# Fewer mask columns in the windowed scores, a row-wise last expert, and more filler products round expert 0's transposes

## The diff under test

1. In `scores_q` the 16 score products come first, and the first of each group of queries starts the bank. The mask is added behind them, on the outer two of the three thirds (32 columns each) of each group's keys; for the very first 32 queries one product of 32 columns adds the middle third as well. The mask's four products of 384 columns become four of 256 and one of 32.
2. For the last expert the down product gives rows: the hidden units are the stationary side and w2 the moving one (256 columns), 24 products for each of three tiles of slots, in the order 2 (64 rows), 0, 1, each in a bank of its own. The copy by ScalarE and the transposes back are left out for it; VectorE weighs and adds each tile as it comes, and GpSimd stores it.
3. The unread products ahead of expert 0's transposes become 13 instead of 8, and 5 more stand behind the transposes.

```diff
                         r = s1_bank(b, h)
-                        for a in range(P // QB):
-                            mm(r[QB * a:QB * a + QB, 0:NT * SEEN], ident_b[:, QB * a:QB * a + QB], mask_q[:, :, :], start=True, stop=False,
-                               skip_group_check=True)
                         for w in range(S // QB):
                             t, a = divmod(w, P // QB)
-                            last = mm(r[QB * a:QB * a + QB, t * SEEN:(t + 1) * SEEN], q_st[p][0:KS_ROWS, h, w * QB:(w + 1) * QB],
-                                      k_st[p][0:KS_ROWS, h * S + w * QB:h * S + w * QB + SEEN], start=False, stop=(w == S // QB - 1),
-                                      skip_group_check=True)
+                            mm(r[QB * a:QB * a + QB, t * SEEN:(t + 1) * SEEN], q_st[p][0:KS_ROWS, h, w * QB:(w + 1) * QB],
+                               k_st[p][0:KS_ROWS, h * S + w * QB:h * S + w * QB + SEEN], start=(t == 0), stop=False,
+                               skip_group_check=True)
+
+                        def thirds(ap):
+                            return ap.rearrange("p (t c j) -> p t c j", t=NT, c=SEEN // QB)
+
+                        mm(r[0:QB, QB:2 * QB], ident_b[:, 0:QB], mask_q[:, 0, QB:2 * QB], start=False, stop=False, skip_group_check=True)
+                        for a in range(P // QB):
+                            last = mm(thirds(r[QB * a:QB * a + QB, 0:NT * SEEN])[:, :, 0:3:2, :], ident_b[:, QB * a:QB * a + QB],
+                                      thirds(mask_q[:, :, :].rearrange("p t j -> p (t j)"))[:, :, 0:3:2, :], start=False,
+                                      stop=(a == P // QB - 1), skip_group_check=True)
                         last.then_inc(s1_full.sem, 1)
...
+            LAST_ORDER, LASTY, last_down_full = [2, 0, 1], [YA[0], YA[1], XT[0]], sem("last_down_full")
...
+                    def last_down(p, e):
+
+                        pe.wait_ge(w2_split.sem, w2_split.at(e, 4))
+                        pe.wait_ge(yt_ready.sem, yt_ready.at(e - 1, KD))
+                        for i in LAST_ORDER:
+                            for m in range(MH):
+                                if i == LAST_ORDER[0]:
+                                    pe.wait_ge(h_split.sem, h_split.at(e, m + 1))
+                                c = slice(i * P, i * P + SR[i])
+                                for n, (h_, w) in enumerate(((h_h, w2_h), (h_l, w2_h), (h_h, w2_l))):
+                                    last = mm(LASTY[i][0:SR[i], 0:D], h_[:, m, c], w[p][:, m, :], start=(m == 0 and n == 0), stop=(m == MH - 1 and n == 2))
+                            last.then_inc(last_down_full, 1)
...
+                        if kind == "last":
+                            last_down(p, e)
+                            return
...
-                    for _ in range(8):
-                        mm(YA[0][:, 0:P], ident[:, :], ident[:, :], start=True, stop=True)
+                    def keep_busy(n):
+
+                        for _ in range(n):
+                            mm(YA[0][:, 0:P], ident[:, :], ident[:, :], start=True, stop=True)
+
+                    keep_busy(13)
                     transpose_rows(0, 0, 0)
+                    keep_busy(5)
                     expert_steps(pe, run)
-                    rows_out(E - 1, E - 1, MH)
...
-                        for k in range(KD):
+                        for k in range(KD) if kind != "last" else ():
                             act.wait_ge(down_full.sem, down_full.at(e, k + 1))
...
+                    def weigh_last(p, e):
+                        dve.wait_ge(gb_in[p].sem, gb_in[p].at(E // 2 - 1, 3))
+                        for k, i in enumerate(LAST_ORDER):
+                            n = SR[i]
+                            dve.wait_ge(last_down_full, k + 1)
+                            v.scalar_tensor_tensor(y_s[p][0:n, i, :], LASTY[i][0:n, 0:D], res[p][0:n, i, ROW_P - D:ROW_P - D + 1], gb[p][0:n, i, :],
+                                                   ALU.mult, ALU.mult).then_inc(y_weighed.sem, 1)
+                            dve.wait_ge(y_weighed.sem, y_weighed.at(e, k + 1))
+                            v.tensor_tensor(y_s[p][0:n, i, :], y_s[p][0:n, i, :], res[p][0:n, i, 0:D], ALU.add).then_inc(last_added, 1)
...
-                    for i in range(3):
-                        pool.wait_ge(last_added, i + 1)
-                        g.tensor_tensor(turn2[:, 3 + i:4 + i], blank_row[:, :], blank_row[:, :], ALU.add)
+                    for k, i in enumerate(LAST_ORDER):
+                        pool.wait_ge(last_added, k + 1)
+                        g.tensor_tensor(turn2[:, 3 + k:4 + k], blank_row[:, :], blank_row[:, :], ALU.add)
                         store_rows(E - 1, 1, i)
```

More of the change, by code:

```diff
@@ L1707, in token_indices, with weigh @@
                                         ).then_inc(token_ready.sem, 1)
-                    def weigh(j, p, e, last=False):
+                    def weigh_last(p, e):
[7 more added lines that the diff above has]
+                            v.tensor_tensor(y_s[p][0:n, i, :], y_s[p][0:n, i, :], res[p][0:n, i, 0:D], ALU.add).then_inc(last_added, 1)
+                    def weigh(j, p, e):
                         dve.wait_ge(ytr_full.sem, ytr_full.at(e, 1))
@@ L1716, in weigh @@
                                                    ALU.mult, ALU.mult).then_inc(y_weighed.sem, 1)
-                            if last:
-                                dve.wait_ge(y_weighed.sem, y_weighed.at(e, i + 1))
-                                v.tensor_tensor(y_s[p][0:n, i, :], y_s[p][0:n, i, :], res[p][0:n, i, 0:D], ALU.add).then_inc(last_added, 1)
                     for i in range(2):
@@ L1727, in _ @@
                     expert_steps(dve, run)
-                    weigh(E // 2 - 1, 1, E - 1, last=True)
+                    weigh_last(1, E - 1)
                 @block.gpsimd
```

## The computation

```python
# attention, 16 heads of 16, window of 64 keys, for each of 8 batches of 512 rows of 256
i = jnp.arange(W)[:, None]
j = jnp.arange(2 * W)[None, :]
base = (j > i) & (j <= i + W)
blk0 = (jnp.arange(nb) > 0)[:, None, None] | (j >= W)[None, :, :]
mask = base[None, :, :] & blk0
sc = jnp.einsum('bhnid,bhnjd->bhnij', Qb, Kw) / np.sqrt(D)
sc = jnp.where(mask[None, None], sc, -jnp.inf)
p = jax.nn.softmax(sc, axis=-1)
...
# mixture of experts: 16 experts, 320 slots each, hidden 1024, on all 4096 rows
h = jax.nn.relu(jnp.einsum('ecd,edh->ech', dispatch, w1))
expert_out = jnp.einsum('ech,ehd->ecd', h, w2)
ans = jnp.einsum('tec,ecd->td', combine_weights, expert_out)
...
x = x + gb * ans
```

## The kernel as it stood

| | before |
|---|---|
| time, median of 3 runs | 746.55 us (742.73 to 748.03) |
| the profiled execution | 749.56 us, span 747.8 us |
| granted TensorE clock, mean | 0.951 |
| TensorE busy | 676.6 us, 90% |
| VectorE busy | 534.6 us, 71% |
| ScalarE busy | 413.4 us, 55% |
| GpSimd busy | 349.4 us, 47% |
| mask products of the scores by query (L637) | x512, 47.0 us busy, idle before them 18.1 us |
| `take_max` (L1076) | x128, 66.4 us busy |

### Profiler output for the unedited kernel

How to read it: one execution, slowest core, us unless ns; L and a number is a source line. 1 busy time by engine, 2 the same in 40 slices (tenths; PEclk the granted TensorE clock), 3 DMA queues, 4 the chain that set the end, 5 groups by cost and what they waited for, 6 DMA issues and landing times. The chain is left out here.

```text
span 747.8 us, 22799 instructions
## 1 busy us (share of the span) xinstructions
PE 676.6 (90%) x9058; PEld 580.7 (78%) x9058; DVE 534.6 (71%) x1464; ACT 413.4 (55%) x864; POOL 349.4 (47%) x365
## 2 busy tenths in 40 slices
PE   7789889899999898999987888799999999999995
PEld 6557668677777686777775765499999999999994
DVE  6767658988889889888785556457776577775662
ACT  3326657666667676666674561255664565654550
POOL 5303104446344354454443341235677666776656
PEclk8858999999999999999999789889999999999998
DMA  7934995856165263571543433475666666676411
GB/s 203 248 89 125 270 213 164 238 168 181 60 178 142 88 184 95 165 196 49 151 142 113 142 127 120 137 258 167 206 208 227 209 216 219 193 242 196 132 48 45
DMA packets 99051, 122.57 MB, mean 164 GB/s; under 512 B 8973, under 2 KB 87912, under 8 KB 98962
## 3 DMA queue, kind: packets, MB, share of 16 engines
q1 hardware_dynamic: 79186, 92.88, 42.2%
q0 software_dynamic: 6656, 17.89, 6.4%
q10 hardware_dynamic: 13120, 10.55, 5.5%
HBM read 64.31 MB, written 28.45 MB: 124 GB/s over the span
## 5 line engine op out<-in xcount | busy, mean ns | idle before, releaser
L868 ACT ACTIVATE p_t<-bank 128x512 f32<-128x512 f32 x128 | 76.2, 596 | 78.3 <-PE bank L674 78.1
L1682 DVE SCALAR_TENSOR_TENSOR h_l<-bank,h_h 128x320 fp32r<-128x320 f32 x128 | 62.3, 487 | 74.1 <-ACT h_h L1643 69.6
L1255 POOL TENSOR_TENSOR parts<-rest,parts 128x512 bf16<-128x512 f32 x32 | 37.3, 1164 | 98.1 <-DVE parts L930 98.1
L1564 PE MATMUL bank<-h_h,w_h 128*128 128x320 f32 x256 | 80.5, 314 | 1.9 <-DVE h_l L1682 0.7
L1564 PE MATMUL bank<-xt_h,w_h 128*128 128x320 f32 x256 | 80.6, 315 | 1.4 <-DVE xt_l L1677 1.4
L1564 PE MATMUL bank<-xt_h,w_l 128*128 128x320 f32 x256 | 80.3, 314 | 0.0
L1564 PE MATMUL bank<-xt_l,w_h 128*128 128x320 f32 x256 | 80.2, 313 | 0.0
L1564 PE MATMUL bank<-h_l,w_h 128*128 128x320 f32 x256 | 79.1, 309 | 0.0
L1564 PE MATMUL bank<-h_h,w_l 128*128 128x320 f32 x256 | 79.1, 309 | 0.0
L1076 DVE TENSOR_REDUCE nmx<-bank 128x4 f32<-128x384 f32 x128 | 66.4, 548 | 13.9 <-PE bank L641 13.4
L832 ACT ACTIVATE bank<-mask_k 128x512 f32<-128x512 bf16 x126 | 75.6, 600 | 0.7
(11 more groups left out here) (260 smaller groups left out, 1915.0 us busy)
## 6 DMA issues: line engine op xcount, KB each, us to landing
q_stack_or_weights<-in_L_ffn_w SPq DMA_DIRECT2D x32, 1024.0 KB, 7.4
q_stack_or_weights<-parts SPq DMA_DIRECT2D x96, 128.0 KB
expert_in<-zero ACTq DMA_DIRECT2D x20, 515.0 KB
k_stack_or_last_rows<-parts SPq DMA_DIRECT2D x48, 128.0 KB, 2.4
k_stack<-parts SPq DMA_DIRECT2D x48, 128.0 KB, 2.4
residual<-expert_in SPq DMA_DIRECT2D x16, 259.0 KB
xin<-in_L_attn_x SPq DMA_DIRECT2D x8, 512.0 KB, 6.1
xg<-expert_in SPq DMA_DIRECT2D x16, 256.0 KB
```

The source lines that it names most:

```text
L868: nc.scalar.activation(p_t[slot % NPT][:, :], S2[slot % 2][:, :], ACT.Exp).then_inc(exp_ready.sem, 1)
L1255: g.tensor_tensor(parts[m][:, 2, :], rest[m % 2][:, :], parts[m][:, 1, :], ALU.subtract).then_inc(p3_ready.sem, 1)
L1564: last = mm(dst, l, r, start=(n == 0), stop=(n == len(terms) - 1))
L1682: v.scalar_tensor_tensor(h_l[:, m, :], UP[m % NU][:, 0:CAP], 0.0, h_h[:, m, :].bitcast(F32), ALU.max, ALU.subtract).then_inc(h_split.sem, 1)
```

## Forecast, written ahead of the run

The prediction took TensorE to bound all three places, with VectorE close behind in attention. Gains of 3.3 us (mask), 2.0 (expert 0) and 1.3 (tail) sum to 6.6: 746.55 - 6.6 = 740.0 us, range 736.0 to 745.0.

## On the chip

New time over old: 1.0047, so close to no change.

| | before | after |
|---|---|---|
| time, median of 20 runs each | 746.24 us (741.33 to 748.87) | 748.66 us (745.11 to 755.08) |
| the profiled execution | 749.56 us, span 747.8 us | 746.99 us, span 745.2 us |
| ratio of times | | 1.0047, 95% interval 1.0028 to 1.0067 |

The changed kernel is slower by about half a per cent, where 740.0 us was predicted. The two profiled executions stand the other way round: before's was longer than any of its 20 timed runs, after's was among the shorter ones of its own. So the two traces show the durations of pieces, but the size of the loss has to come from timed runs. A run more than 1.5% above the fastest of its kernel counts as slow and is left out of the ratios, not of the medians; here that is one run of six of the kernel without a mask, at 762.50 us.

The account below looks back on a forecast made before the run.

Parts of the forecast that it names:

- TensorE bounds attention, so somewhat over half of 5.8 us counts: Attention's mask: 0.045 us less for each of 128 heads, 5.8 us of TensorE's queue, part becoming waiting; 3.3 us gained.
- The granted clock might fall in attention: Attention: lighter queue lets clock fall to 0.50, six microseconds in each of eight batches, some 760 us; slower by over 1%: 0.04.
- The added unread products keep the clock up and bring 2.0 us: Expert 0's start: added products fill idle time around the transposes, clock holds; 2.5 us on TensorE, 2.0 counted because of VectorE.
- The row-wise last expert brings 1.3 us, since GpSimd's stores end last: Tail: longer down product, but copy and transposes fall away; GpSimd's stores end at 743.6 instead of 745.04; gain 1.3 us.

## Looking back

### Why the prediction was wrong

**The main cause.** The cheaper mask was forecast to bring 3.3 us and lost time instead, and it loses measurably in the first two of the eight batches only. With the new mask in these two alone the kernel took 751.66 us against 748.30 (ratio 1.0050, 95% interval 1.0026 to 1.0074); with it in the other six alone 748.41 us (ratio 0.9992, 0.9966 to 1.0018). With the mask change alone in all eight the kernel took 751.22 us against 745.48 (ratio 1.0083, 1.0048 to 1.0118). The order of the products isn't the reason: scores first and the mask behind them at full width gave 0.9980. The prediction priced one place of the steady steps and multiplied by 128 heads; it had no term for the first two batches.

**What the traces say of how it is lost.** About 100 us into the program TensorE stops for 0.9 to 5.9 us, depending on the trace, and waits for nothing that the profile shows. The stop comes at a place in its instruction stream: 2447 to 2453 products and weight loads in, or about 256 or 250 fewer in kernels whose stream has another length by then. At the longest of these stops the DMA share was 1.00. In all ten traces that show the stop, a packet of kind "instruction" ended 1.2 to 2.4 us before TensorE went on. The Trainium skill, "Runtime: NRT & Kernel Launch", section "Instruction fetch mechanics", says that the instruction memory is refilled in blocks of 256 instructions by a DMA queue of the sequencer's own, and calls the cost of a boundary "mostly hidden". The steps of 250 to 256 and the packets agree with this; if the stop is such a boundary, it isn't hidden here, with up to 5.9 us at full DMA.

The added product for each head moves this place from the scores of the next batch into the products with the values, for which ScalarE and VectorE wait. VectorE then waited 4.8 us (changed kernel), 6.1 us (mask change alone), 9.5 us (first two batches alone) and 4.2 us (no mask at all), against 1.4 to 2.6 us in the other seven traces. In the trace with the new mask in the first two batches the stop was followed by 5 us at a granted clock of 0.55, and the time from `take_max` at 82.13 us to that at 137.71 us was 55.6 us, against 51.5 us with the new mask in the other six batches only.

That this stop makes up the whole half per cent is argued, not shown. In the traces with stops of about 3 us the same stretch was hardly longer (50.3 us in the changed kernel's, 51.5 us with the mask change alone, 50.8 us before), and no run moved the stop without touching the mask. The clock is an open candidate for part of it: the mean granted clock was 0.947 with the mask change alone against 0.955 beside it, and 0.949 with the new mask in the first two batches against 0.952.

**"TensorE bounds attention, so somewhat over half of 5.8 us counts."** This step failed. The price of one head was right: 0.12 us for the mask and not 0.17. But with 0.8 us less of products in a step, four steps took 49.74 us on average and not 49.76, and the six later batches with the new mask gained nothing that can be measured. Adding 0.9 us of mask products to a step made it 0.3 us longer. Taking all of them out made it 1.0 us and more longer, with half clock in each. TensorE's 92% of busy time was no bound: its waits for VectorE's maximum grew as its work shrank (from 9.8 to 11.1 us between 150 and 400 us), and VectorE's waits for TensorE and ScalarE stayed at about 30 us in both. And in each of the three traces with the new mask there, one step had a stretch at half clock and was 0.5 to 0.8 us longer than its neighbours, about what one step was to gain.

**"The granted clock might fall in attention."** This was named as the way to a slower kernel, at six microseconds of half clock in every batch. With the mask out altogether it came about: a step had such a stretch each time, the mean clock fell from 0.955 to 0.923, and the kernel took 755.07 us against 745.48. With the change it didn't in that size. One steady step in the trace of the changed kernel had half clock (from 192.8 us, during a wait of 1.17 us for VectorE's maximum) and was 0.7 us longer than the next; the mean clock of its 20 runs was 0.950, and 0.952 in runs with the new mask in the six later batches, the same as before's beside them (0.9525). The Trainium skill, "TensorE: Matmul & The Clock Gate", section "A second HAM failure mode: psum-queue depth-cycling", describes this kind of loss: small idle times of TensorE between groups of products, from cycling through PSUM banks, make the clock change back and forth. The run without a mask agrees: its half clock began at the wait of 1.42 us for the bank that VectorE had to free, with TensorE busy for 1.24 of 2 us before.

**"The added unread products keep the clock up and bring 2.0 us."** The mechanism was right in part, the term mis-sized. At expert 0's first products the clock stayed at 1.00: 30 of them ran in 4.7 us, where 21 had taken 5.7. But half clock fell on the added products themselves: 26 passes took 4.77 us by the trace, the transposes waited for them, and the first product of expert 0 came 1.0 us later. From the first transfer to expert 1's transposes it was 32.22 us before and 30.74 after, 1.5 us less. With 8 products, two traces had 32.2 us and six had 29.6 to 29.9; with 18, all three had 30.7 to 30.8. So the term is a gain of 1.5 us or a loss of about 0.9, depending on where half clock falls, and one trace of before had shown its worse case. Alone, the added products took 746.95 us against 745.48 (ratio 1.0031, 1.0006 to 1.0055), a loss of 0.4 to 4.1 us where a gain of 2.0 was forecast; the 0.9 us lie within that, and whether there is more stays open.

**"The row-wise last expert brings 1.3 us, since GpSimd's stores end last."** Right in its mechanism, and a little smaller. From expert 1's transposes to the end it was 237.2 to 237.4 us in every trace with the old last expert, and 236.1 and 236.4 in the two with the new one: 0.8 to 1.3 us. The stores of the last expert now follow those of the one before without a gap: the last ended 4.07 us after the last one of expert 14, where it had been 5.55. (By its own figures, 743.6 us and not 745.04, the prediction should have counted 1.4 us here.) Both experts' changes together took 744.73 us against 745.48 (ratio 0.9994, 0.9971 to 1.0017): at most 2.2 us of the 3.3 forecast for them.

### What to carry to other kernels

Before a saving is multiplied by its count, look whether the period of a steady step is made by the engine that loses the work: two engines at 92% and 87% that wait for each other gave back little of what one of them saved. A stretch that occurs once, at the start, deserves its own look: an added instruction for each item can move a stop of the instruction stream onto work that other engines wait for, and with the DMA share at 1.00 one such stop lasted 5.9 us. And where before's profiled execution is longer than its timed runs, a clock dip that it shows at one place is one sample, not the price of that place.

### What the runs showed of the hardware

TensorE stopped at a place counted in instructions, 2447 to 2453 products and weight loads in, for 0.9 to 5.9 us in different traces; a packet of kind "instruction" of 0.02 MB ended 1.2 to 2.4 us before it went on, and the DMA share was 1.00 at the longest stop. Less work on TensorE gave a slower kernel: no mask products at all brought half clock into every steady step from 190 us on and cost 1.24% (interval 0.74 to 1.74%). With a quarter of the mask's columns gone, one steady step in each of three traces had a stretch at half clock, begun during a wait of 1.17 us for VectorE.
